# Graph attention over 8192 nodes: tiles of every eighth row, and outputs kept in SBUF until the last load

**Profile.** One profiled execution on the slowest core, in us unless ns is written; L12 is line 12 of the kernel. 1 busy time (PEld: TensorE's weight loads), 2 busy tenths in 40 slices (PEclk: granted clock), 3 DMA queues, 4 the chain that ended last, 5 costly groups with the idle time before them and its releaser, 6 DMA issues.

```text
span 787.0 us, 13063 instructions
## 1 busy us (share of the span) xinstructions
PE 573.8 (73%) x2756; PEld 378.6 (48%) x2757; DVE 674.1 (86%) x2670; ACT 561.9 (71%) x679; POOL 450.8 (57%) x397
## 2 busy tenths in 40 slices
PE   0686568867787768777787778877787777877776
PEld 0672235545455545544455445444454554545455
DVE  8834889989899888989989898998889989899875
ACT  1799977777677777777777776777777777678610
POOL 3002576666665665666656666566665765656661
PEclk9989888878887887878878787878878878788875
DMA  8999999999999999999999999999999999999410
GB/s 257 416 328 325 418 412 413 412 416 415 416 414 413 417 413 415 414 416 414 415 415 414 419 412 414 414 414 416 414 415 411 415 415 416 413 404 415 151 35 19
DMA packets 69042, 299.09 MB, mean 380 GB/s; under 512 B 11939, under 2 KB 29476, under 8 KB 36258
## 3 DMA queue, kind: packets, MB, share of 16 engines
q1 hardware_dynamic: 47522, 277.17, 87.1%
q0 software_dynamic: 12288, 17.55, 6.4%
q10 hardware_dynamic: 9216, 4.20, 1.8%
HBM read 298.78 MB, written 8.52 MB: 390 GB/s over the span
## 4 chain that ended last, share of the span: by engine, by line
DMA 44%; PE 25%; DVE 11%; ACT 9%; issue 8%; POOL 1%; DVEq 1%; ACTq 0%; SPq 0%; POOLq 0%
DMA adj_ring<-in_adj_dram 44%; PE words L1194 8%; PE summed L1231 7%; ACT edge L524 5%; DVE edge L733 3%; PE words L1183 3%; PE small L1216 2%; ACT edge L530 2%; PE summed L1228 2%; DVE work L917 2%; PE summed L1232 1%; PE words L1156 1%; DVE work L851 1%; DVE stats L690 1%; DVE share_more L905 1%
## 5 line engine op out<-in xcount | busy, mean ns | idle before, releaser
L476 POOL DMA_INDIRECT near_all<-table,index x320 | 368.0, 1150 | 161.4 <-issue 161.4
L524 ACT ACTIVATE edge<-adj_ring 128x2048 bf16<-128x2048 f32 x128 | 243.8, 1906 | 42.4 <-DMA adj_ring<-in_adj_dram 22.6
L1194 PE MATMUL words<-edge,eye_bits 128*128 128x512 bf16 x1024 | 269.1, 402 | 3.4 <-ACT edge L530 3.4
L530 ACT ACTIVATE edge<-edge 128x2048 bf16<-128x2048 bf16 x128 | 244.4, 1910 | 4.0
L733 DVE TENSOR_SCALAR edge<-adj_ring 128x2048 bf16<-128x2048 f32 x128 | 158.9, 1242 | 15.3 <-DMA adj_ring<-in_adj_dram 15.1
L1194 PEld LDWEIGHTS words<-edge,eye_bits 128*128 128x128 bf16 x1024 | 100.8, 112 | 141.5 <-issue 54.9
L482 POOL DMA_INDIRECT near_all<-table,index x64 | 76.0, 1188 | 157.3 <-issue 122.0
L1216 PE MATMUL small<-child_more,work 128*128 128x44 f32 x128 | 31.6, 342 | 160.4 <-DVE work L851 160.4
L1231 PE MATMUL summed<-work,eye 128*128 128x128 f32 x640 | 136.0, 391 | 1.0 <-DVE work L921 1.0
L1231 PEld LDWEIGHTS summed<-work,eye 128*128 128x128 f32 x640 | 127.0, 297 | 1.2 <-DVE work L921 1.2
L1216 PEld LDWEIGHTS small<-child_more,work 128*128 128x128 f32 x128 | 24.8, 242 | 164.8 <-DVE child_more L845 164.8
(11 more groups left out here) (103 smaller groups left out, 771.1 us busy)
## 6 DMA issues: line engine op xcount, KB each, us to landing
adj_ring<-in_adj_dram SPq DMA_DIRECT2D x256, 1024.0 KB, 17.9
near_all<-table,index POOLq DMA_INDIRECT x384, 5.7
table<-near_all SPq DMA_DIRECT2D x4, 1056.0 KB, 11.3
out_dram<-out_stage ACTq DMA_DIRECT2D x64, 64.0 KB
att_all<-in_L_gnn_att_weight_dram SPq DMA_DIRECT2D x1, 128.0 KB, 3.1
w_aug<-in_L_gnn_weight_dram SPq DMA_DIRECT2D x1, 64.0 KB, 2.0
x_all<-in_x_dram SPq DMA_DIRECT2D x4, 0.5 KB, 9.8
table<-mean_stage SPq DMA_DIRECT2D x1, 0.5 KB
```

The costliest lines, as they stand in the source:

```text
L476: pool.indirect_dma_start(near[k][:, s, :], None, table, bass.IndirectOffsetOnAxis(ap=index[k][:, s:s + 1].bitcast(U32), axis=0), bounds_c ...
L524: nc.scalar.activation(edge[b][:, q * CHUNK:(q + 1) * CHUNK], adj_ring[:, b * CHUNKS + q, :], ACT.Sign) \
L530: nc.scalar.activation(edge[b][:, q * CHUNK:(q + 1) * CHUNK], edge[b][:, q * CHUNK:(q + 1) * CHUNK], ACT.Relu).then_inc(edges_by_scalar, 1)
L1194: done = nc.tensor.matmul(words[b][:, h * BANK:(h + 1) * BANK], eye_bits[:, c, :], edge[b][:, at:at + BANK], start=False, stop=(c == BITS ...
```

**Starting point.**

| what | value |
|---|---|
| time, median of 3 runs | 787.91 us (786.94 to 788.57) |
| profiled execution: its own time, its span | 788.9 us, 787.0 us |
| VectorE, TensorE, ScalarE, GpSimd busy | 86%, 73%, 71%, 57% of the span |
| bytes moved by DMA | 299.09 MB, mean 380 GB/s |
| chain that ended last | DMA 44%, TensorE 25%, VectorE 11%, ScalarE 9% |

**Reference program.**

```python
h = jnp.maximum(_layernorm(x, axis=-1), 0.0)
wh = jnp.matmul(h, weight).reshape(n, H, OUT_PER_HEAD)
logit_parent = jnp.einsum('nhf,hf->nh', wh, att_weight[:, :OUT_PER_HEAD])
logit_child = jnp.einsum('nhf,hf->nh', wh, att_weight[:, OUT_PER_HEAD:])
e = jax.nn.leaky_relu(logit_parent[:, None, :] + logit_child[None, :, :], 0.2)
att = jax.nn.softmax(jnp.where(adj[..., None] > 0, e, -9e15), axis=1)
x = x + jnp.einsum('njh,jhf->nhf', att, wh).reshape(n, -1)
```

**Modification.** A tile becomes every eighth row of a block of 1024 rows: tile 8c+a holds rows 1024c + 8p + a on partition p. So eight tiles of `x`, of the table and of the output are runs of eight rows in DRAM for one partition, 4 KB of `x` or of the output and 4.1 KB of the table. A chunk of `adj` still takes 8 KB from each of 128 rows, which are now eight rows (256 KB) apart. ScalarE copies a finished tile over its place in `x_all`, whose last reader it was, and issues no store. SyncE stores the output in nine parcels, all issued behind the last load of `adj`: three of 16 tiles, one of eight, one of four and four of one tile. A fallback for rows with too many edges, which these inputs do not need, follows the new order of rows and loads its `x` anew.

```diff
-    SENT = 6
+    KEPT = 6
...
+    TURN = WORDS // P
+    TURNS = SET // TURN
...
+    PARCELS = (16, 32, 48, 56, 60, 61, 62, 63, 64)
...
-    x_rows = x.rearrange("(t p) d -> p t d", p=P)
-    adj_rows = adj.rearrange("(t p) j -> p t j", p=P)
-    out_rows = out.rearrange("(t p) d -> p t d", p=P)
-    table_rows = table[0:N, :].rearrange("(t p) c -> p t c", p=P)
+    x_rows = x.rearrange("(c p a) d -> p c a d", c=BITS, p=P)
+    adj_rows = adj.rearrange("(c p a) j -> p c a j", c=BITS, p=P)
+    out_rows = out.rearrange("(c p a) d -> p c a d", c=BITS, p=P)
+    table_blocks = table[0:N, :].rearrange("(b p) r -> p b r", p=P)
+    table_rows = table[0:N, :].rearrange("(c p a) r -> p c a r", c=BITS, p=P)
...
-                sp.dma_start(x_all[:, k * SET:(k + 1) * SET, :], x_rows[:, k * SET:(k + 1) * SET, :]) \
+                sp.dma_start(x_all[:, k * SET:(k + 1) * SET, :].rearrange("p (c a) d -> p c (a d)", a=TURN),
+                             x_rows[:, k * TURNS:(k + 1) * TURNS, :, :].rearrange("p c a d -> p c (a d)")) \
                     .then_inc(x_landed[k], 16)
...
-            def load_tile(t, b):
+            def load_tile(turn, a):
+                t, b = turn * TURN + a, a % 2
...
-                    sp.dma_start(adj_ring[:, s:s + 1, :], adj_rows[:, one(t), q * CHUNK:(q + 1) * CHUNK]) \
+                    sp.dma_start(adj_ring[:, s:s + 1, :], adj_rows[:, one(turn), a, q * CHUNK:(q + 1) * CHUNK]) \
                         .then_inc(adj_landed[s], 16)
...
-                sp.dma_start(table_rows[:, k * SET:(k + 1) * SET, :], near_all[:, k * SET:(k + 1) * SET, :]) \
+                sp.dma_start(table_rows[:, k * TURNS:(k + 1) * TURNS, :, :].rearrange("p c a r -> p c (a r)"),
+                             near_all[:, k * SET:(k + 1) * SET, :].rearrange("p (c a) r -> p c (a r)", a=TURN)) \
                     .then_inc(table_sent, 16)
...
-            load_tile(3, 1)
-            with sp.Fori(2, TILES // 2) as i:
-                for b in range(2):
-                    load_tile(2 * i + b, b)
+            for a in range(3, TURN):
+                load_tile(0, a)
+            with sp.Fori(1, BITS) as turn:
+                for a in range(TURN):
+                    load_tile(turn, a)
+            first = 0
+            for last in PARCELS:
+                sp.wait_ge(out_staged, last)
+                turn, a = divmod(first, TURN)
+                turns, rows = max(1, (last - first) // TURN), min(TURN, last - first)
+                sp.dma_start(out_rows[:, turn:turn + turns, a:a + rows, :].rearrange("p c a d -> p c (a d)"),
+                             x_all[:, first:last, :].rearrange("p (c a) d -> p c (a d)", a=rows)).then_inc(out_sent, 16)
+                first = last
...
-            def send_out(t, b, before):
+            def keep_out(t, b):
                 act.wait_ge(tile_summed, t + 1)
-                wait(act, out_sent[b], 16 * before)
-                nc.scalar.activation(out_stage[b][:], summed[b][:, 0:D], ACT.Copy).then_inc(out_staged, 1)
-                act.wait_ge(out_staged, t + 1)
-                act.dma_start(out_rows[:, one(t), :], out_stage[b][:].unsqueeze(1)).then_inc(out_sent[b], 16)
+                nc.scalar.activation(x_all[:, one(t), :].squeeze(1), summed[b][:, 0:D], ACT.Copy) \
+                    .then_inc(out_staged, 1)
```

More of the change, by code:

```diff
@@ L87, in gat_kernel @@
     EXP_ONE = 127 + POS_BITS
+    PARCELS = (16, 32, 48, 56, 60, 61, 62, 63, 64)
+    assert PARCELS[-1] == TILES
     table = nc.dram_tensor("table", [N + 1, ROW], F32, kind="Internal").ap()
-    x_rows = x.rearrange("(t p) d -> p t d", p=P)
-    adj_rows = adj.rearrange("(t p) j -> p t j", p=P)
-    out_rows = out.rearrange("(t p) d -> p t d", p=P)
-    table_rows = table[0:N, :].rearrange("(t p) c -> p t c", p=P)
+    x_rows = x.rearrange("(c p a) d -> p c a d", c=BITS, p=P)
[3 more added lines that the diff above has]
+    table_rows = table[0:N, :].rearrange("(c p a) r -> p c a r", c=BITS, p=P)
     with ExitStack() as ctx:
@@ L158, in gat_kernel @@
         ends_after = work[0][:, FETCHED + 3, :]
-        out_stage = [sb(f"out_stage{b}", [P, D], F32) for b in range(2)]
+        redo_x = sb("redo_x", [P, D], F32)
         w_aug = sb("w_aug", [P, AUG], F32)
@@ L293, in gat_kernel @@
         out_staged = sem("out_staged")
-        out_sent = [sem(f"out_sent{b}") for b in range(2)]
+        out_sent = sem("out_sent")
+        redo_x_landed = sem("redo_x_landed")
         fullest_made = sem("fullest_made")
@@ L390, in load_tile @@
                         wait(sp, signs_taken, chunks_of(t - 2, q, SCALAR_CHUNKS))
-                    sp.dma_start(adj_ring[:, s:s + 1, :], adj_rows[:, one(t), q * CHUNK:(q + 1) * CHUNK]) \
+                    sp.dma_start(adj_ring[:, s:s + 1, :], adj_rows[:, one(turn), a, q * CHUNK:(q + 1) * CHUNK]) \
                         .then_inc(adj_landed[s], 16)
             load_tile(0, 0)
-            load_tile(1, 1)
+            load_tile(0, 1)
             for k in range(PIECES):
                 if k == 1:
-                    load_tile(2, 0)
+                    load_tile(0, 2)
                 sp.wait_ge(group_staged, SET // GROUP * (k + 1))
-                sp.dma_start(table_rows[:, k * SET:(k + 1) * SET, :], near_all[:, k * SET:(k + 1) * SET, :]) \
+                sp.dma_start(table_rows[:, k * TURNS:(k + 1) * TURNS, :, :].rearrange("p c a r -> p c (a r)"),
+                             near_all[:, k * SET:(k + 1) * SET, :].rearrange("p (c a) r -> p c (a r)", a=TURN)) \
                     .then_inc(table_sent, 16)
@@ L415, in _ @@
             sp.reg_mov(redone, 0)
-            for b in range(2):
-                sp.wait_ge(out_sent[b], 16 * (TILES // 2))
+            sp.wait_ge(out_sent, 16 * len(PARCELS))
             with sp.If(some > 0):
                 sp.dma_start(mean_all[:], table[MEAN_ROW, :].partition_broadcast(P)).then_inc(mean_landed, 16)
[L420 to L438, removed]
@@ new lines, in _ @@
+                with sp.Fori(0, BITS) as turn:
+                    for a in range(TURN):
+                        t = turn * TURN + a
+                        flag = sp.value_load(flags[0:1, one(t)], min_val=0, max_val=P)
+                        with sp.If(flag > 0):
+                            again = sp.snap(redone, min_val=0, max_val=TILES)
+                            sp.dma_start(redo_x[:].unsqueeze(1), x_rows[:, one(turn), a, :]).then_inc(redo_x_landed, 16)
+                            with sp.Fori(0, 2 * TILES) as k:
+                                j = k % TILES
+                                done = sp.snap(blocks, min_val=0, max_val=2 * TILES * TILES)
+                                sp.wait_ge(block_used, done + 1)
+                                sp.dma_start(adj_block[:].unsqueeze(1),
+                                             adj_rows[:, one(turn), a, bass.ds(j * P, P)]).then_inc(block_landed, 16)
+                                sp.dma_start(table_block[:].unsqueeze(1), table_blocks[:, one(j), :]) \
+                                    .then_inc(block_landed, 16)
+                                sp.reg_add(blocks, blocks, 1)
+                            sp.wait_ge(redo_staged, again + 1)
+                            sp.dma_start(out_rows[:, one(turn), a, :], redo_out.unsqueeze(1)).then_inc(redo_sent, 16)
+                            wait_apart(sp, redo_sent, again * 16 + 16)
+                            sp.reg_add(redone, redone, 1)
+                        with sp.Else():
+                            sp.nop()
@@ L439, in _ @@
                         sp.nop()
-                    sp.nop()
                 sp.nop()
@@ L609, in step @@
                 listed, fk, _ = at(i, r, LISTED)
-                sent, sk, before = at(i, r, SENT)
+                kept, sk, _ = at(i, r, KEPT)
                 converting = is_tile(now) and not (isinstance(now, int) and now < 2)
@@ L622, in step @@
                     keep_ends(listed, fk % 2)
-                if is_tile(sent):
-                    send_out(sent, sk % 2, 2 * before + sk // 2)
+                if is_tile(kept):
+                    keep_out(kept, sk % 2)
             every_step(act, step)
-            for b in range(2):
-                act.wait_ge(out_sent[b], 16 * (TILES // 2))
             act.wait_ge(flags_made, 2)
@@ L1127, in _ @@
                         dve.wait_ge(redo_end_step, again * 4 + 4)
+                        dve.wait_ge(redo_x_landed, again * 16 + 16)
                         nc.vector.tensor_tensor(redo_out.unsqueeze(1),
                                                 redo_acc[:].rearrange("p h f -> p (h f)").unsqueeze(1),
-                                                x_all[:, one(t), :], ALU.add).then_inc(redo_staged, 1)
+                                                redo_x[:].unsqueeze(1), ALU.add).then_inc(redo_staged, 1)
                         wait_apart(dve, redo_staged, again + 1)
```

**Predicted.** The prediction took the DMA engines to bound the kernel from about 70 us until the adjacency is read. It summed -10 + 1 - 2 = -11 us to 777 us, range 766 to 785.

**After the run.** Change in run time: -1.2%.

The kernel takes 777.19 us (median of 4 runs, 777.0 to 779.71) against 787.42 us before (median of 4, 785.06 to 788.57): ratio 0.9881, 95% interval 0.985 to 0.9912. The profiled execution of after has a span of 775.4 us, that of before 787.0 us.

The account below looks back on a forecast made before the run.

Parts of the forecast that it names:

- -10 us: In the DMA-bound stream: taking out some 57 output stores, 3.7 MB, saves 10 us.
- +1 us: In the run-down behind the last load: gathers that meet the moved stores cost 1 us.
- -2 us: At the start: x and table in 4 KB runs save 2 us, not 7 us, since ScalarE is busy and frees the ring.
- price by bytes: In the saturated stream: some 57 stores, 3.7 MB at 414 GB/s, cost 9.0 us.
- packet time: In the saturated stream: the store queue holds 1.8% of the span, 14.2 us, of which 57/64 is 12.6 us.
- The feared other side: In the adj stream: rows 256 KB apart read 3% more slowly cost 20 us, giving 797 us; slower overall had chance 0.12.

**Why the prediction was right.**

The forecast was a sum of three terms: -10 us for the stores taken out of the saturated stream, +1 us for gathers that meet them in the run-down, and -2 us for longer runs at the start. In all this was -11 us, or 777 us. Measured were 777.19 us, 10.2 us less than before. The mechanism of the first term held and makes most of the gain. That the sum came out so closely is in part luck: measured one at a time, the terms are less sharp than the total.

**The main cause is that the output's bytes left the saturated read stream.** From 100 to 700 us the DMA moves 414 to 416 GB/s with a share of 1.01 to 1.02 in all eight kernels that were run: it is saturated, and more bytes in it make it longer, not faster. With only the order of rows changed and the stores left in the stream, the kernel took 787.16 us (ratio to before 0.9994, 0.9979 to 1.0009). With only the stores moved and the old order of rows, it took 779.89 us (0.9902, 0.987 to 0.9934). With 48 of the finished tiles stored within the stream again, in long runs, the kernel after rose from 777.2 to 783.7 us, and with those 48 stored twice to 790.7 us: 6.5 us and 7.0 us for 3.1 MB each, where the bytes at 414 GB/s would take 7.6 us.

**The size of the term.** The forecast had two prices for some 57 stores, 9.0 us by bytes and 12.6 us by the time that their packets took, and took 10 us between them. How much the move measured depends on the kernel in which it is made. With the new order of rows it is 10.0 us (787.16 to 777.19 us), with the old order 7.5 us (787.42 to 779.89 us). Put back one tile at a time by SyncE in 512 byte packets, the stores cost 0.12 us each (54 tiles, 783.86 us), eight tiles at a time in 4 KB packets 0.14 us each (48 tiles, 783.66 us). That is 7 to 8 us for 57. The price by bytes is 0.16 us each, that by packet time 0.22 us. So the runs decide for bytes, and even these overstate the cost of SyncE's stores a little; why packet time overstates it more, they do not show.

**What the forecast did not weigh.** Before, ScalarE issued the stores, and its next conversion waited 19.2 us in all for the copy that had to come first. That looks like a second cause, but by itself it costs nothing that shows. A form of the kernel after in which ScalarE issues a store of one row per tile, with the same waits, has 19.6 us of such waits again and takes 776.6 us. A chunk of `adj` lands 17.8 us after its issue there, and a ScalarE that is 0.7 us late in 28 places does not hold up the stream, which still moves 414 to 415 GB/s. Something of 2 to 3 us stays open all the same: with SyncE storing 54 tiles in 512 byte packets the kernel took 783.86 us, with ScalarE's stores 787.16 us, and three tiles more in the stream are worth 0.5 us of these 3.3. In the two profiled executions another 1.2 us are there by 70 us, before any output is stored. Whether full stores from ScalarE's own queue disturb the loads was not tried.

The Trainium skill, "DMA: Bandwidth & Descriptors", section "Issuing engines are not separate DMA queues", states that DMAs started by any engine run on the same 16 DMA engines and interleave. The trace agrees as far as the main cost goes: 54 tiles stored from SyncE's queue cost 6.7 us, some 57 from ScalarE's 10.0 us, with the 2 to 3 us that stay open.

**The run-down.** The +1 us, for gathers that meet the stores there, did not show. From the last conversion of an `adj` chunk to the end it is 43.7 us before and 43.5 us after. Over all kernels that were run it is 42.8 to 45.1 us, so a cost of 1 us could not be told in any case. The 1 MB parcels of output land 17.9 us after their issue, as an `adj` chunk does (18.7 us).

**The start.** The -2 us, for the longer runs of `x` and the table, is not resolved. With the stores left in the stream, the new order of rows takes 0.3 us off (787.16 against 787.42 us; by the interval at most 1.7 us). With the stores moved it takes 2.7 us off (777.19 against 779.89 us, intervals overlapping). The traces show no gain at the start. `x` lands sooner and the first `adj` load is issued at 4.2 instead of 12.1 us, but the first conversion starts at 33.4 us before and after and the first gather at 71.9 and 71.6 us. With the new order of rows alone they start at 34.4 and 72.9 us. ScalarE, which prepares the table and frees the ring, is busy 9.4 and 9.9 of 10 us from 50 to 70 us in both. SyncE waits longer for it before the table's stores, 32.0 us where it was 24.3:

```profile
SPq L400 <- ACT parent L543: 24.3, 3, 13.9
```

```profile
SPq L408 <- ACT parent L563: 32.0, 3, 20.6
```

The saved DMA time becomes idle time: over the first 70 us the DMA share falls from 0.99 to 0.84, while the rate goes only from 320 to 324 GB/s, 0.3 MB or 0.7 us of the stream:

```profile
0.00:70.00 70.00, 37.68 (x224) 30.56 (x225) 45.49 (x180) 47.07 (x110) 6.81 (x13) 0.95 0.99 320
```

```profile
0.00:70.00 70.00, 36.69 (x223) 29.71 (x225) 45.85 (x183) 47.26 (x110) 6.80 (x13) 0.95 0.84 324
```

Of each pair the first row is of the kernel before, the second of the kernel after. So the total of -11 us was met by a move worth 7.5 to 10.0 us and an order of rows worth 0.3 to 2.7 us, which together make 10.2 us.

**The feared other side.** The way to a slower kernel was that rows of `adj` 256 KB apart would be read more slowly, at 797 us if by 3%. They are not: 414 to 415 GB/s at either distance. The Trainium skill, "DMA: Bandwidth & Descriptors", section "Latency and other measured facts", lists row pitches at large powers of two as slow, from 512 KiB on, for copies between HBM tensors; no run here has such a pitch, and at 256 KB the trace shows no loss.

**What to carry to other kernels.**

When one transfer stream is saturated and sets the time, every byte in it costs close to its price at the stream's rate (here 6.5 and 7.0 us where that price was 7.6 us), in short packets as in long ones. A transfer that nobody waits for belongs behind the stream, where the engines are idle. Price such a move by bytes at the measured rate rather than by the summed packet times, and allow some 2 us either way: the same move measured 7.5 us in one kernel and 10.0 us in another. Waits that disappear in the trace along with a gain are not thereby its cause: here 19 us of one engine's waits came back without the bytes, and the time did not move.

**What the runs showed of the hardware that was not expected.**

Packets of 512 bytes had no price of their own that shows inside the stream of 8 KB reads, but they had one outside it. From 10 to 20 us, while the rest of `x` is loaded and the first `adj` loads follow it, the rate is 314 GB/s with `x` in 512 byte runs and 424 GB/s in 4 KB runs:

```profile
10.00:20.00 10.00, 0.00 (x0) 0.00 (x0) 8.84 (x45) 1.86 (x5) 0.00 (x0) 1.00 1.06 314
```

```profile
10.00:20.00 10.00, 0.00 (x0) 0.00 (x0) 8.85 (x45) 1.86 (x5) 0.00 (x0) 1.00 1.03 424
```

The first of these rows is of the kernel before, the second of the kernel after. The DMA share is over 1 in both, so the short packets cost DMA time there. With only the stores moved (512 byte runs) the rate was 316 GB/s, with only the order of rows changed (4 KB runs) 422 GB/s. A store of a quarter of the table landed 11.3 us after its issue in 528 byte runs and 5.2 us after it in long ones (the row is of the kernel before):

```profile
table<-near_all SPq DMA_DIRECT2D x4, 1056.0 KB, 11.3
```

Short runs also held the issuing engine: issuing one of the four loads of `x` took SyncE 2.47 us (median) before and 0.47 us after, so the first `adj` load was issued at 12.1 us before and at 4.2 us after:

```profile
L380 SPq DMA_DIRECT2D x_all<-in_x_dram x4: 848/2466/3140, 1.8 to 8.9; - x4
```

```profile
L386 SPq DMA_DIRECT2D x_all<-in_x_dram x4: 426/470/969, 1.7 to 3.2; - x4
```

Why the same size shows no price among long reads, the runs do not show.
